# Gated linear attention: products of the gates behind the state update

### What does this kernel compute?

```python
q, k, v = x @ Wq + bq, x @ Wk + bk, x @ Wv + bv
g = sigmoid(x @ Wg + bg)
def step(state, qkvg):
    qt, kt, vt, gt = qkvg
    state = gt[:, :, None] * state + kt[:, :, None] * vt[:, None, :]
    return state, einsum('bs,bst->bt', qt, state)
```

### What does the change do?

The products leave the levels. A new function `totals` makes the seven of a group at the end of the step before, behind the state update, on the whole width of 512 gates, each waiting for the one before it. A level's multiplication now itself signals the next level.

```diff
--- before.py
+++ after.py
@@ -319,6 +319,7 @@
     HALVES = 2
     LEVELS = 8 * HALVES
     STEPS = 8 * HALVES
+    TOTALS = 7
 
 
 
@@ -376,7 +377,7 @@
     normT_done, normT_ready = sem("normT_done"), sem("normT_ready")
     q_done, k_done, g_done, v_done = sem("q_done"), sem("k_done"), sem("g_done"), sem("v_done")
     q_ready, k_ready, g_ready, v_ready = sem("q_ready"), sem("k_ready"), sem("g_ready"), sem("v_ready")
-    level_done, decay_ready = sem("level_done"), sem("decay_ready")
+    level_done, decay_ready, total_ready = sem("level_done"), sem("decay_ready"), sem("total_ready")
     masked_ready, diagonal_ready = sem("masked_ready"), sem("diagonal_ready")
     off_ready, scores_ready = sem("off_ready"), sem("scores_ready")
     keys_done, keys_ready, update_done, state_ready = sem("keys_done"), sem("keys_ready"), sem("update_done"), sem("state_ready")
@@ -724,6 +725,9 @@
         return step
 
     def vector(dve):
+        def by_two(ap):
+            return ap.rearrange("p (b h) -> p b h", h=2)
+
         def decay(n, p, i, half):
 
             cols = G // HALVES
@@ -736,8 +740,7 @@
                 return
             m = 1 << (i - 1)
             nb = cols // (2 * m)
-            gates = (g[:, p] if i == 1 else tot[i - 1])[:, half * 2 * nb:(half + 1) * 2 * nb].rearrange(
-                "p (b h) -> p b h", h=2)
+            gates = by_two((g[:, p] if i == 1 else tot[i - 1])[:, half * 2 * nb:(half + 1) * 2 * nb])
 
 
             both = qk[:, p].rearrange("p w g -> p (w g)")[:, m * (half + 1):m * (half + 1) + 2 * (G - m)]
@@ -745,12 +748,22 @@
             both = both.rearrange("p w (b h m) -> p w b h m", h=2, m=m)[:, :, :, 0]
             dve.wait_ge(level_done, LEVELS * n + HALVES * i + half + 1)
             dve.wait_ge(decay_ready, STEPS * n + HALVES * (i - 1) + half + 1)
-            if i == 7 and half == 0 and n >= 1:
+            if half == 0 and i >= 2:
+                dve.wait_ge(total_ready, TOTALS * n + i - 1)
+            nc.vector.tensor_tensor(both, both, broadcast(gates.rearrange("p b h -> p h b").unsqueeze(3), [P, 2, nb, m]),
+                                    ALU.mult).then_inc(decay_ready, 1)
+
+        def totals(n, p):
+
+            dve.wait_ge(g_ready, n + 1)
+            if n >= 1:
+                dve.wait_ge(decay_ready, STEPS * n)
                 dve.wait_ge(state_ready, T * n)
-            nc.vector.tensor_tensor(both, both, broadcast(gates.rearrange("p b h -> p h b").unsqueeze(3), [P, 2, nb, m]),
-                                    ALU.mult)
-            nc.vector.tensor_tensor(tot[i][:, half * nb:(half + 1) * nb], gates[:, :, 0], gates[:, :, 1],
-                                    ALU.mult).then_inc(decay_ready, 1)
+            for i in range(1, TOTALS + 1):
+                if i >= 2:
+                    dve.wait_ge(total_ready, TOTALS * n + i - 1)
+                gates = by_two(g[:, p] if i == 1 else tot[i - 1])
+                nc.vector.tensor_tensor(tot[i], gates[:, :, 0], gates[:, :, 1], ALU.mult).then_inc(total_ready, 1)
 
         def step(k, p, parts=ALL):
             b, c = live(k - 1, groups), 1 in parts and live(k - 2, groups)
@@ -862,7 +875,7 @@
             if b:
 
                 dve.wait_ge(update_done, n + 1)
-                dve.wait_ge(decay_ready, STEPS * n + STEPS)
+                dve.wait_ge(total_ready, TOTALS * (n + 1))
                 for t in range(T):
                     update = update_ps[:, t * S:(t + 1) * S]
                     leaving = state[:, (r * T + t + 1) % (2 * T)]
@@ -874,6 +887,8 @@
                         last = nc.vector.scalar_tensor_tensor(leaving, state[:, r * T + t], tot[7][:, t:t + 1], update,
                                                               ALU.mult, ALU.add)
                     last.then_inc(state_ready, 1)
+            if live(k, groups):
+                totals(k, p)
             if k == 0:
                 quantizer.powers_on_vector(dve)
```

### What does the profiler show before the change?

One profiled execution on the slowest core, in us unless ns is written; L12 is line 12 of the kernel. 1 busy time (PEld: TensorE's weight loads), 2 busy tenths in 40 slices (PEclk: granted clock), 3 DMA queues, 4 the chain that ended last, 5 costly groups with the idle time before them and its releaser, 6 DMA issues.

```text
span 480.0 us, 8756 instructions; the slowest of 8 cores (473.7 to 480.0 us)
## 1 busy us (share of the span) xinstructions
PE 370.4 (77%) x3089; PEld 241.0 (50%) x3089; DVE 381.3 (79%) x715; ACT 277.2 (58%) x602; POOL 201.4 (42%) x282
## 2 busy tenths in 40 slices
PE   0646696777775667999988879686589699999966
PEld 0333272363554534666645645353255456666643
DVE  2177959979896798999998897784599898999861
ACT  2031151351625867888879755866766966775541
POOL 2083303723202355687767443432333432653320
PEclk9955977975987789999999979659889989999997
DMA  7650000000000000000000000000000000000000
GB/s 204 100 167 2 1 1 1 1 1 2 1 3 0 0 1 2 1 2 1 0 2 3 0 1 1 1 1 0 1 1 2 22 1 23 25 23 23 23 23 23
DMA packets 9614, 8.31 MB, mean 17 GB/s; under 512 B 1873, under 2 KB 9314, under 8 KB 9570
## 3 DMA queue, kind: packets, MB, share of 16 engines
q1 hardware_dynamic: 9570, 7.74, 6.2%
HBM read 5.64 MB, written 2.10 MB: 16 GB/s over the span
## 4 chain that ended last, share of the span: by engine, by line
PE 26%; ACT 10%; issue 8%; DVE 3%; POOL 3%; POOLq 0%; ACTq 0%; DVEq 0%
PE banks L1196 13%; PE banks L1243 8%; ACT f_xT L1297 2%; PE banks L1256 1%; ACT L1389 1%; POOL f_t L1134 1%; PE banks L1179 1%; ACT L1326 1%; PE banks L1190 1%; PE banks L1281 1%; DVE f_s_conv L1567 1%; ACT f_unused L1332 1%; PE banks L1182 1%; ACT f_silu L1326 1%; ACT w_rows L1391 1%
## 5 line engine op out<-in xcount | busy, mean ns | idle before, releaser
L1134 POOL TENSOR_TENSOR f_t<-f_t,f_inverse 128x960 f32<-128x960 f32 (+2 forms) x38 | 60.5, 1592 | 89.5 <-DVE f_inverse L1556 89.4
L1196 PE MATMUL banks<-gateT,f_xT 128*128 128x192 f16 (+1 forms) x384 | 72.7, 339 | 30.7 <-ACT f_xT L1297 30.7
L1196 PE MATMUL banks<-upT,f_xT 128*128 128x512 f16 (+1 forms) x384 | 68.1, 317 | 0.0
L1196 PEld LDWEIGHTS banks<-gateT,f_xT 128*128 128x128 f16 x384 | 35.6, 104 | 59.9 <-ACT f_xT L1297 36.2
L1526 DVE SCALAR_TENSOR_TENSOR f_total<-f_magic,f_t 128x960 f32<-128x960 f32 (+2 forms) x38 | 39.3, 1034 | 24.2 <-ACT f_magic L1307 23.9
L1196 PEld LDWEIGHTS banks<-upT,f_xT 128*128 128x128 f16 x384 | 33.7, 100 | 17.2 <-issue 0.2
L1499 DVE TENSOR_REDUCE f_scale<-f_t 128x60 f32<-128x960 f32 (+2 forms) x38 | 37.6, 990 | 4.8 <-ACT f_t L1338 1.9
L1541 DVE SCALAR_TENSOR_TENSOR f_on_grid<-f_magic,f_total 128x960 f16<-128x960 f32 (+2 forms) x38 | 38.0, 999 | 0.6
L1307 ACT ACTIVATE f_magic<-f_t 128x960 f32<-128x960 f32 (+2 forms) x38 | 33.2, 873 | 1.8 <-POOL f_t L1134 1.4
L1179 PE MATMUL banks<-ident,f_parts 128*128 128x128 f16 x320 | 29.6, 225 | 5.5 <-ACT f_hT L1302 2.9
L1491 DVE SCALAR_TENSOR_TENSOR f_t<-banks,units,f_silu 128x704 f32<-128x704 f32 x32 | 28.1, 877 | 7.1 <-ACT f_silu L1326 7.0
(11 more groups left out here) (191 smaller groups left out, 897.3 us busy)
## 6 DMA issues: line engine op xcount, KB each, us to landing
x_res<-L_attn_a_x SPq DMA_DIRECT2D x4, 512.0 KB, 7.5
out<-x_res SPq DMA_DIRECT2D x8, 256.0 KB, 2.1
w_rows<-L_ffn_w_down SPq DMA_DIRECT2D x1, 704.0 KB, 16.7
w_rows<-L_ffn_w_gate SPq DMA_DIRECT2D x1, 640.0 KB, 7.4
w_rows<-L_ffn_w_up SPq DMA_DIRECT2D x1, 640.0 KB, 15.3
w_qkg<-L_attn_a_Wq SPq DMA_DIRECT2D x1, 128.0 KB, 4.0
w_qkg<-L_attn_a_Wk SPq DMA_DIRECT2D x1, 128.0 KB, 4.0
w_qkg<-L_attn_a_Wg SPq DMA_DIRECT2D x1, 128.0 KB, 3.9
```

What stands on the lines that cost most here:

```text
L1134: nc.gpsimd.tensor_tensor(t, t, broadcast(inverse[:, blocks].unsqueeze(2), [P, count, QBLOCK]), ALU.mult).then_inc(t_ready, 1)
L1196: last = nc.tensor.matmul(out[:, first:end], xT[:, n % 2, c], w[:, side, wc, first:end], start=j == 0, stop=j == len(passes) - 1)
```

### How long did it take before?

| what | value |
|---|---|
| time, median of 3 (lowest to highest) | 481.93 us (480.99 to 483.3) |
| the profiled execution: time, span of its slowest core | 481.79 us, 480.0 us |
| VectorE busy | 381.3 us, 79% |
| TensorE busy | 370.4 us, 77% |
| ScalarE busy | 277.2 us, 58% |
| GpSimd busy | 201.4 us, 42% |

### What was expected?

The prediction took VectorE as nearly always busy in the attention stage. Gains of 2.7 us in steps 2 to 4 minus 0.7 us in step 1 gave 2.0 us, so 480.0 us, between 477.3 and 482.8.

### What happened to the run time?

Faster: a run takes 1.0% less time than it did.

The changed kernel takes 477.59 us (median; before, in the same comparison, 481.87 us). Over the runs that can be compared (one of 505.43 us, in which the cores of one half of the chip show a lower granted clock, is left out) the ratio is 0.9895, with a 95% interval of 0.9862 to 0.9928: 5.1 us less on 481.87, 3.5 to 6.6 us. The forecast was 2 us less.

The account below looks back on a forecast made before the run.

Parts of the forecast that it names:

- steps 2 and 3 gain about 1.1 us each: Attention steps 2 and 3: removing products frees VectorE's queue, while the 1.9 us chain mostly hides in waits; about 1.1 us gained each.
- the first size's share: VectorE's queue per group: the fourteen products cost 1.56 us, or 1.14 us without those of the first size.
- 0.7 us lost: Step 1, no state update to hide the chain: products meet GpSimd, 1.6 us lost, about 0.9 us won back.
- The strongest way to slower: Step boundaries: seven serial products meet GpSimd, each held up to 2.5 us; about 484 us; chance 0.14 for slower.
- gains about 0.5 us: Attention step 4: gains only about 0.5 us, since its second half waits for ScalarE's weight parts.

### Why the forecast had the direction right and the size too small

**Main cause.** The kernel gained 5.1 us (ratio 0.9895) where 2.0 us were forecast. The largest single part, 3.1 to 3.6 us of step 2, comes from the products of the last size, two values per partition: the second of them stood behind a GpSimd instruction for 2.54 us while TensorE waited for it. Moving the products of that size alone shortened step 2 from 32.77 to 29.70 us and the whole to a ratio of 0.9908; putting them back in the changed kernel lengthened step 2 from 28.56 to 32.21 us; cutting the GpSimd instruction to 128 columns, with nothing moved, shortened step 2 by 3.3 us on cores 0 to 3 and the second product to 0.35 us. That is about half of the 6.4 us that the four steps lost in the mean of the cores. The six other sizes, with the earlier signal of their levels, are the other half: moved without the last one they shortened the steps by 3.1 us, 2.3 us of it in step 3.

Part of the price goes with TensorE's clock, though no run changed the clock alone. With the blocked product (in the kernel before, and with the last product put back) the granted clock in the 3 us ahead of step 2's state update was 0.50 to 0.58 on every core, behind a wait of 3.09 us on core 6; with the change it was 1.00 on six cores, with that product alone moved on seven, with the GpSimd instruction cut on six. VectorE's wait for TensorE's products for the state update went with it, from 0.92 to 0.07 us with the change.

**The step that failed** is the term "steps 2 and 3 gain about 1.1 us each". Measured were 4.2 us (32.77 to 28.56) and 2.9 us (30.77 to 27.87). It priced a product by the distance to the next multiplication, 0.14 us for the second size and less behind it, as if each ran undisturbed. Yet the maximum of 2537 ns stood beside the median of 169 ns in the very row that was used. VectorE's time above the usual duration of its multiplications and products (the median of the same shape), summed over a step, fell from 7.9 to 5.0 us in step 2 and from 6.1 to 4.7 us in step 3. In step 2 these instructions, chain included, kept VectorE 2.9 us less; its idle time behind the state update fell by 0.9 us, since the chain runs there; its wait for TensorE's products for the state update fell by 0.85 us, and other waits grew by 0.5 us: 2.9 + 0.9 + 0.85 - 0.5 = 4.2 us. In step 3 the same terms are 1.3 + 1.9 - 0.3 = 2.9 us (all means of the cores). The forecast knew that GpSimd holds VectorE up, and counted it only where the moved chain would meet it.

**Dropping the first size's share**, 0.4 us a step, was also too careful: ahead of step 3 VectorE had waited 2.10 us behind the state update on core 6 (2.25 us in the mean), and the chain of 1.84 us fits in. Ahead of step 2 it had waited 1.03 us in the mean, not the 1.40 us of core 6 that the forecast used, and the first decay there came 1.0 us later.

**Step 1: "0.7 us lost"** by the chain, which has no state update ahead of it there. The step ended 0.25 us shorter (32.70 to 32.45 us). That the chain would meet GpSimd there was right: it took 6.9 us. But the time blocked was only traded, 7.1 us before and 7.2 us after, and the first decays behind the chain ran freely. With the earlier signal alone step 1 was 1.7 us shorter, so that the signal may have paid for the chain's delay; no run takes the two apart. The strongest way to slower, serial products held up at more boundaries, didn't occur: the chains at the other boundaries took 1.8 us each.

**Step 4: "gains about 0.5 us".** It lost 0.94 us (29.30 to 30.24 us). The granted clock goes with it. These rows are the stretches between the state update of group 2 and the first decay of group 3 on core 6, before and after (busy us of each engine; PEclk is the granted clock, as a share of 2.4 GHz):

```profile
130.90:133.90 3.00, 2.57 (x77) 2.16 (x77) 1.32 (x5) 1.84 (x5) 0.00 (x0) 1.00 0.00 0
```

```profile
119.90:122.90 3.00, 3.00 (x44) 2.70 (x43) 1.73 (x9) 1.45 (x5) 0.00 (x0) 0.50 0.00 0
```

TensorE ran at 2.4 GHz there before and at 1.2 GHz after. Ahead of the fall it had waited 1.03 us for VectorE; before the change that wait was 0.59 us. The first decay of step 4 began 2.9 us behind the state update instead of 1.6 us, with the seven products done 0.93 us earlier, waiting for TensorE. The lower clock came on six of eight cores, and step 4 took 30.30 to 31.74 us there; on cores 3 and 4, where the clock stayed at 1.00 in the 1.5 us behind the state update as on all cores before, the first decay began 1.90 us behind it and step 4 took 28.00 and 28.71 us. With the GpSimd instruction cut as well, step 4 took 28.44 to 28.76 us on the three cores at 1.00 and 30.22 to 31.71 us on the five at 0.50. Without the fall in clock the forecast gain came, 0.5 us and more. That the shorter step 3 brings the lower clock about was not tested by a run.

**Release of TensorE.** With the multiplication alone signalling the level and all products left in place, the kernel took as long as before (ratio 1.0003): steps 1 and 2 became 1.7 and 1.1 us shorter, steps 3 and 4 0.45 and 1.16 us longer. The blocked products, 2.30 and 2.54 us, stayed in VectorE's own queue. So the signal is not the main cause.

**What stays open.** The four steps lost 6.4 us in the mean, the whole 5.1 us. The mean core did keep the gain: in the profiled executions the mean of the eight cores' spans fell by 6.5 us, from 477.1 to 470.6 us. But the time is that of the slowest core, which stood 2.9 us above the mean before and 5.7 us after. From step 4's end on, core 6 needed 321.3 us after and 319.9 us before, core 4 316.1 and 319.9 us. Likewise, cutting the GpSimd instruction alone shortened the mean of the spans from 477.1 to 474.8 us, and the time only to a ratio of 0.9982. Why the cores lie further apart with the change is not known; no run takes it apart.

### What carries over to other kernels?

A short instruction's price isn't its duration but what it may stand behind: look at the maximum beside the median, and match the end of the long one with another engine's rows. When small work leaves a stretch, ask which instruction then runs beside the other engine; here it was one that reads PSUM and needs no turn. A gain in a step is only a gain in the end once the next steps are seen to keep it, and a wait of TensorE may cost more than its length: look at the granted clock behind it.

### What did the runs show of the hardware?

VectorE's products with both inputs in SBUF end within 0.02 us of the GpSimd instruction they met (94.74 and 94.72 us), its longer multiplications 0.3 us behind it (91.38 and 91.09 us on core 2 of the changed kernel), while the masking, with one input in PSUM, runs beside it in 0.94 us. The Trainium skill, page "SBUF — State Buffer", section "SBUF: two separate sides", says that whichever of a GpSimd instruction that reads SBUF and a VectorE instruction with two SBUF inputs starts first holds a shared pair of ports for its whole length, and the other is blocked; the trace agrees, with 2.54 us for a product that took 0.15 us elsewhere.

Between two GpSimd instructions in a row one multiplication of VectorE slipped in, 0.41 us at 91.86, without delay, as the second began at 91.89; the product behind it was held. It was so on all eight cores of the kernel before. On core 0 of the changed kernel both multiplications of the last level were held, 4.99 us for the two, and step 2 took 30.63 us, 2.5 us more than the 28.10 us of cores 5 to 7.
